# Another merge order of the same chains and another plan of PSUM banks in a two-layer kernel on eight cores

### Which function is being tuned?

```python
# x: (2, 2048, 256), float32
# layer 0, mixer (1) and SwiGLU
q, k, v = split(rms(x) @ w_qkv.T);  q = rms(q);  w = exp(rms(k))
y = sigmoid(q) * cumsum(w * v) / (cumsum(w) + 1e-06)
u, g = split(y @ w_swiglu.T)                       # 2 x 1024 wide
x = layernorm(x + (x + (u * silu(g)) @ w_out.T))
# layer 0, low-rank experts: top 2 of 6, rank 16
x = layernorm(x + x @ W_base + b_base + (x @ A_s) @ B_s + routed_experts(x))
# layer 1, mixer
conv = silu(causal_conv4(x @ in_proj.T));  dt = softplus(conv . dt_w + dt_b)
state = scan(s = exp(-dt * exp(A_log)) * s + dt * Bp * conv)
x = layernorm(x + ((Cp * state + Dp * conv) * sigmoid(x @ gate_proj.T)) @ out_proj.T)
# layer 1, experts: top 2 of 8 (176 wide) and a shared one (352 wide)
return layernorm(x + routed_swiglu(x) + shared_swiglu(x))
```

### What was edited?

The strings of `ORDER` and `BANKS` are replaced. Each chain has the same steps in the same sequence as before, and each engine's string the same number of each letter; how the chains are interleaved differs, from the first letter on. Nothing else is changed. The plan of banks still uses banks 2 to 7. The beginnings, middles and ends of the strings, cut:

```diff
 ORDER = {
-    "PE": ("AAAAAAAAABBABBBBBBBAAABBBBHHHAAHHAAAAAAHHAHHHHHBBHAHHHBBBBABBHABAHHHBHHHHHHHHBHHBBHHHLLHHHHLHHHLLHHA"
...
-           "HRRTHTHRRRRHHRRHHRHRLLHHHHHRLHRRRRHLHLHHHHHHHHHHTLTLTTHHLHTLLTRRLLLLRTTRRLHLLTHHHLRHRHHTLHLLLLRHHHHH"
-           "HHRRHHHHRRRRHHRRHHRHRHHHHRHHHRRRRHHHHHHHHHHHTTHHTTTTHHHHTHHHHTTHHHHTHHHHHHHHHHHHHHHHTHHHHHHHHHHHHHHH"
+    "PE": ("BBAAAAAAAAABBBABBBBAAABBBBHHHAAHHAAAAAAHHAHHAHHHHHHAHBBAAHHHHBBBBBBHHHBHBHHHHHHHBHHBBAAHHHHLHHLHHHHH"
...
+           "HHRRTTHRRRRHHRRHHRHHRHHLLHHHHHRLHRLLRRHRHHLHLHHHHHHLHTTTTLLHTTRRLLLRLRRTTLLHHTHRHRLLHHRHHTHHHHRRHHHR"
+           "RRRLHLLLLHHHHHRRRRHHHHHHRHRRRRHHHHHHHHHHHHHTTHHHTTTTHHHHTHHHHTTHHHHTHHHHHHHHHHHHHHHHTHHHHHHHHHHHHHHH"
            "HHHHHHHHHHHHHHHHHHH"),
-    "ACT": ("AWWWWAAWBAAAAWAAAAWAABBWWBBBBBWBBBWBBAWAWAAAWWAAAAABAABBBBHHAAHBHHAAAABBBAAABABBHHAABWBHHWWHHWBWBBWB"
+    "ACT": ("BAWWBBWAAWWAAAAAWAAAWAABWBBWBBBBBBBAWAAAAWWWAAAAWAWAABBBBBHHAHABHHAAABAAABBAAAABBHHBWHHWHHAWBBWHHAAH"
...
-    "DVE": ("WAWWWAAWWBWWBBWAWAAAWAWAAAAAAABAAAABBABWBWBBBBBBABHBAAHBBBWBWWHBHBWAHBWAAAHAWWWAAAAHWAAABHAAAALABBBL"
+    "DVE": ("WBAWWBWAAWBWWWWAWAAAAAAAAAAABWAAAABBABWBWWBBBBBBABHBABAHBBWBWWHAHAAAWHABWHWAABHBAAWAAAAAAAHAWLBWLWHH"
...
-    "POOL": ("ABAAABBBAAAAAHHABBBBBHAHAHBHBHBHLHAAHAHAHAHBBHBBBHHALAARBLBBHHHHHABBAHHBBHAAABRLHRHAALALHHHHHHAAAARH"
+    "POOL": ("BAAAABBBAAAAAHHABBABBAHBHHHHBHBAABAAHALHHHHHHHBBBABBAARLBLHBAABHHHHBBHHAAHRBBABRLHHLHLAAHAHHHHAAAARB"
...
-    "SP": ("AWWWBWWLRWWWABWWWAWWWBABLRLRTT"),
+    "SP": ("BAWWWWWLRWWWABWWWAWWBWALBRLRTT"),
 }
-BANKS = ("2345672345672345672345672345672345672343567352647352647352647352647352645732645732645726457264576245"
+BANKS = ("2345672345672345672345672345672345672345672345672345672345672345672345672345647235647235647236472364"
...
```

More of the change, by code:

```diff
@@ L138 @@
 ORDER = {
-    "PE": ("AAAAAAAAABBABBBBBBBAAABBBBHHHAAHHAAAAAAHHAHHHHHBBHAHHHBBBBABBHABAHHHBHHHHHHHHBHHBBHHHLLHHHHLHHHLLHHA"
-           "AHHHHAAAAALALHBBHAHLABBBBBBBHBLLAHLLBAALLBHHHBLLLLHRRHHLHLHLRHHHRRHHLLHHHHHRHHRHHHRHHLLAAHLAAALLALAL"
-           "RRALARRRRLALHRRHRHRHAHAAHLLRHRRRHRHHLLLLHHHHHHLHHHLLLHBBHHLHRRLLBBRLLBRRRHBBBBHHRBHRHHHHRRBHBBHHHHHH"
-           "HRRTHTHRRRRHHRRHHRHRLLHHHHHRLHRRRRHLHLHHHHHHHHHHTLTLTTHHLHTLLTRRLLLLRTTRRLHLLTHHHLRHRHHTLHLLLLRHHHHH"
-           "HHRRHHHHRRRRHHRRHHRHRHHHHRHHHRRRRHHHHHHHHHHHTTHHTTTTHHHHTHHHHTTHHHHTHHHHHHHHHHHHHHHHTHHHHHHHHHHHHHHH"
-           "HHHHHHHHHHHHHHHHHHH"),
@@ L151 @@
-    "DVE": ("WAWWWAAWWBWWBBWAWAAAWAWAAAAAAABAAAABBABWBWBBBBBBABHBAAHBBBWBWWHBHBWAHBWAAAHAWWWAAAAHWAAABHAAAALABBBL"
[L152 to L157, removed]
+    "PE": ("BBAAAAAAAAABBBABBBBAAABBBBHHHAAHHAAAAAAHHAHHAHHHHHHAHBBAAHHHHBBBBBBHHHBHBHHHHHHHBHHBBAAHHHHLHHLHHHHH"
+           "HHLALLAAAAAAHHALBBHLHABAABLBBBBHBHLLHHBHHLLLLBHBRLLBHHHLLRHHLRHLLLLHRRHHHHRHRHHHRHHHHRRAHRRRLLRHLRRL"
+           "LLHLRRLHAHLRLRRRRHAAAAAAHAHLLHAHLLALAHHAHHHLHHHBBLHLHLLBBBBBLBBLRRLLBLHRHHRRRHHHHRHRHHHHRRBHBBHHHHHH"
+           "HHRRTTHRRRRHHRRHHRHHRHHLLHHHHHRLHRLLRRHRHHLHLHHHHHHLHTTTTLLHTTRRLLLRLRRTTLLHHTHRHRLLHHRHHTHHHHRRHHHR"
+           "RRRLHLLLLHHHHHRRRRHHHHHHRHRRRRHHHHHHHHHHHHHTTHHHTTTTHHHHTHHHHTTHHHHTHHHHHHHHHHHHHHHHTHHHHHHHHHHHHHHH"
+           "HHHHHHHHHHHHHHHHHHH"),
@@ new lines @@
+    "ACT": ("BAWWBBWAAWWAAAAAWAAAWAABWBBWBBBBBBBAWAAAAWWWAAAAWAWAABBBBBHHAHABHHAAABAAABBAAAABBHHBWHHWHHAWBBWHHAAH"
+            "HABABBABBBWHBBBABAAWWAHHAAHWWHHBWWHHAAWHHBBBBHHLLHHBHHLHABBBLAABAABABAAAALBBHLABBAAAABBBBBBABHHBAAAH"
+            "HLLHHLLLLLLLBLLLRBBLLHHBLLRBBHLHRLLLLBBBRHHHHRAABHRBABHHHRRAHHRRRRRLRLRRRRLRRLLRRLHHARRRRRAAAAAAAAAH"
+            "AHLLHHLLLALLLAAHHAALLAHHLHLLBBLAAAAABLLBBBBBBLBBBLRRLLLHRHHRHRHHRHHHBHHBBBBHHRRHBHHRRRBRRBRRBRRBBRRH"
+            "RHHHRRHLLHHRLHHRLRRRHHLHHLHHTTHTTTTTTLTLTRRLLLLLLRLLLLTTRHLHRLHTRHHHTLLHRRHHRRRRRRLRRHLLHRRRRHHLRRLH"
+            "HRHRRHRRHHHHHHTTHHTTTTTTTTHHHTTHHHHHHHHTHHHHTHHHHHHHHHHHHHHHH"),
@@ new lines @@
+    "DVE": ("WBAWWBWAAWBWWWWAWAAAAAAAAAAABWAAAABBABWBWWBBBBBBABHBABAHBBWBWWHAHAAAWHABWHWAABHBAAWAAAAAAAHAWLBWLWHH"
+            "BBBLBWHAWHLBBHBBAABBBWHBLHBBLBWHBWLLLLLLLLLLLLLBRARBRAAABALRHAAAALAAALALAAALAHBHLLBBBBLLLLLLLHBBLBBL"
+            "LLBLLRBBHLBBLLLLLRLBBBHLRLRLLRRRRRLRRRRRLLHLRLLLLHRLLRLRLRLHARBHRRLLARRRRLRLRRRHRRRRRLLLLLLLLLLLLLRL"
+            "RRRRRRHLALLLRLRRRRLRRLRRRHRLRLAAAAALLLALHLALLLALAHAAAAAALLHALABBLRRRRLRLLLLLRRLRRLBLLLHRLRLRRRRLRRRR"
+            "RRLRLHLRLBBBHBHRHRRRBRBBBHBRRBBHBRRBBHBBRRRRRLRRRLRRRHRRLHLRHRRRRLRLHHLLLLLLRLRLRLRLLRLRRLRHRRLRHRHT"
+            "TLLLTLTTTRLRLRRTTTTRTRLLLLTTLRLRLRRTTRRLRRRRRRLRLLTLHTLTTRTHTTTTTTTTTRTHRLRHRHLLLLRRLHHRRRRRRRRRHRHR"
+            "LRLLLLHRLHLLRRRRLLRLHLHHHRRRRRHRRHRHRRHRRHTTHTTTTHHTTTHHTTTTTTTHTHHHTTTHTHTTTTHTTTTTTTTHTHHHHHHHHHHH"
@@ L158 @@
             "HHHHHHTTTT"),
-    "POOL": ("ABAAABBBAAAAAHHABBBBBHAHAHBHBHBHLHAAHAHAHAHBBHBBBHHALAARBLBBHHHHHABBAHHBBHAAABRLHRHAALALHHHHHHAAAARH"
-             "BHBBHRHHRHHHBBBBLHHHHHHHHTLTTTLRTHHRHRHHHHHHHHHTTTTHTHTHHHHHHHHHHHHHHT"),
-    "SP": ("AWWWBWWLRWWWABWWWAWWWBABLRLRTT"),
-}
-BANKS = ("2345672345672345672345672345672345672343567352647352647352647352647352645732645732645726457264576245"
[L164 to L167, removed]
+    "POOL": ("BAAAABBBAAAAAHHABBABBAHBHHHHBHBAABAAHALHHHHHHHBBBABBAARLBLHBAABHHHHBBHHAAHRBBABRLHHLHLAAHAHHHHAAAARB"
+             "BBHHRHHHRHHHBBBBLHHHHHHLHHLTTTTRTHRHRHHHHHHHHHHTTTTHTHTHHHHHHHHHHHHHHT"),
@@ new lines @@
+    "SP": ("BAWWWWWLRWWWABWWWAWWBWALBRLRTT"),
+}
+BANKS = ("2345672345672345672345672345672345672345672345672345672345672345672345672345647235647235647236472364"
+         "7236472536472536472536472536472536472536472345762345762345762345762354235273645642567432567432567432"
+         "5674325674325674256375634757247254673254673254673267327326732673276326726226726543726543726543726543"
+         "7653675326745326745326745326767456372456327475467352467352467352467352467352473524673524673524673524"
+         "673524673")
```

### What does the profiler show before the change?

How to read it: one execution, slowest core, us unless ns; L and a number is a source line. 1 busy time by engine, 2 the same in 40 slices (tenths; PEclk the granted TensorE clock), 3 DMA queues, 4 the chain that set the end, 5 groups by cost and what they waited for, 6 DMA issues and landing times.

```text
span 433.2 us, 7618 instructions; the slowest of 8 cores (422.8 to 433.2 us)
## 1 busy us (share of the span) xinstructions
PE 377.5 (87%) x2616; PEld 264.9 (61%) x2616; DVE 318.6 (74%) x920; ACT 305.4 (71%) x654; POOL 147.8 (34%) x200
## 2 busy tenths in 40 slices
PE   1754998899999999999997989979898899999884
PEld 0542876587756655675556677566667666656762
DVE  3688666977769975669799599982968978386633
ACT  4896999998569874585986765957665786464432
POOL 1245453356521257413214224331063032024223
PEclk9985788778888888899999899977699999699968
DMA  7960287000020000010000000000000000000100
GB/s 179 323 208 26 77 237 223 19 2 0 26 73 2 1 2 0 2 48 3 26 0 0 2 2 1 26 1 2 0 2 0 3 2 0 2 1 2 39 2 13
DMA packets 7135, 17.01 MB, mean 39 GB/s; under 512 B 648, under 2 KB 5384, under 8 KB 6584
## 3 DMA queue, kind: packets, MB, share of 16 engines
q1 hardware_dynamic: 7096, 16.52, 13.0%
HBM read 16.00 MB, written 0.52 MB: 38 GB/s over the span
## 4 chain that ended last, share of the span: by engine, by line
PE 51%; ACT 17%; DVE 16%; issue 6%; DMA 5%; POOL 5%; SPq 0%; POOLq 0%; DVEq 0%; ACTq 0%
PE bank L642 15%; PE bank L644 14%; PE bank L643 14%; ACT L926 6%; DMA pj<-in_wpack_dram 5%; PE bank L849 3%; DVE X L1427 3%; DVE drive L1474 2%; PE bank L660 2%; ACT X L1094 2%; ACT hTh L1037 1%; DVE drive L1468 1%; POOL hTl L1601 1%; ACT pj L1090 1%; ACT sg L1028 1%
## 5 line engine op out<-in xcount | busy, mean ns | idle before, releaser
L1601 POOL TENSOR_TENSOR hTl<-sg,hTh 128x256 f16<-128x256 f32 (+5 forms) x76 | 62.0, 819 | 182.2 <-ACT hTh L1037 182.2
L926 ACT ACT_TABLE_LOAD x60 | 77.0, 1283 | 17.6 <-PE bank L644 13.5
L642 PE MATMUL bank<-yTh,Wh 128*128 128x256 f16 (+1 forms) x192 | 67.2, 350 | 5.6 <-POOL yTl L1591 3.3
L644 PE MATMUL bank<-yTh,Wl 128*128 128x256 f16 (+1 forms) x192 | 67.3, 350 | 0.0
L643 PE MATMUL bank<-yTl,Wh 128*128 128x256 f16 (+1 forms) x192 | 67.3, 350 | 0.0
L642 PE MATMUL bank<-Wh,hTh 128*128 128x256 f16 (+1 forms) x184 | 53.3, 290 | 6.8 <-POOL hTl L1601 6.4
L1028 ACT ACTIVATE sg<-bank 128x256 f32<-128x256 f32 (+5 forms) x76 | 32.4, 428 | 37.1 <-PE bank L644 34.0
L1380 DVE SCALAR_TENSOR_TENSOR sg<-bank,sg 128x256 f32<-128x256 f32 (+5 forms) x76 | 35.9, 474 | 29.3 <-PE bank L644 20.3
L643 PE MATMUL bank<-Wl,hTh 128*128 128x256 f16 (+1 forms) x184 | 53.1, 289 | 0.0
L644 PE MATMUL bank<-Wh,hTl 128*128 128x256 f16 (+1 forms) x184 | 53.0, 288 | 0.0
L1427 DVE SCALAR_TENSOR_TENSOR X<-pj,sm,X 128x256 f32<-128x256 f32 (+1 forms) x72 | 42.3, 608 | 3.8 <-ACT X L1094 2.8
(11 more groups left out here) (187 smaller groups left out, 949.6 us busy)
## 6 DMA issues: line engine op xcount, KB each, us to landing
xa<-in_x_dram SPq DMA_DIRECT2D x8, 256.0 KB, 3.2
drive<-in_wpack_dram SPq DMA_DIRECT2D x2, 1024.0 KB, 10.4
mine_y<-in_wpack_dram SPq DMA_DIRECT2D x1, 1024.0 KB, 12.8
tok<-in_x_dram SPq DMA_DIRECT2D x4, 256.0 KB, 8.2
pj<-in_wpack_dram SPq DMA_DIRECT2D x1, 1024.0 KB, 15.4
tok<-in_x_dram SPq DMA_DIRECT2D x2, 512.0 KB, 5.1
X<-in_wpack_dram SPq DMA_DIRECT2D x1, 1014.0 KB, 16.0
pj<-in_wpack_dram SPq DMA_DIRECT2D x1, 896.0 KB, 6.4
```

The lines of the kernel that those rows point to most:

```text
L642: pe.matmul(dst, lhs[0], rhs[0], start=first, stop=False, skip_group_check=True)
L644: return pe.matmul(dst, lhs[1], rhs[0], start=False, stop=last, skip_group_check=True)
L926: act.preload_act_table_set(functions)
L1601: pool.tensor_tensor(hTl[0:m, n % HR, 0:cols], sg_of(which, u, i)[0][0:m], hTh[0:m, n % HR, 0:cols], ALU.subtract).then_inc(h_lo, 1)
```

### How long did it take before?

| | |
|---|---|
| time, median of 3 runs | 435.95 us (434.07 to 436.59) |
| profiled execution: its time | 435.0 us |
| its span on the slowest core | 433.2 us |
| spans of the eight cores | 422.8 to 433.2 us |
| mean granted TensorE clock of the cores | 0.876 to 0.954 |
| busy: PE / DVE / ACT / POOL | 377.5 / 318.6 / 305.4 / 147.8 us |
| chain that ended last, by engine | PE 51%, ACT 17%, DVE 16%, issue 6%, DMA 5%, POOL 5% |
| ScalarE table loads | 60, 77.0 us, 1283 ns each |

### Faster or slower?

| | before | after |
|---|---|---|
| time, median | 436.27 us | 421.06 us |
| profiled execution: time / span | 435.0 / 433.2 us | 422.57 / 420.8 us |
| spans of the eight cores | 422.8 to 433.2 us | 411.5 to 420.8 us |
| PE busy on the slowest core | 377.5 us | 360.0 us |
| mean granted clock of the cores | 0.876 to 0.954 | 0.928 to 0.951 |

A forecast was written before the change was run, and what follows sets the result against it. The prediction took TensorE to bound most of the kernel, with 377.5 us busy and some 56 us idle. From 435.95 us, 2 us gained in middle waits and almost nothing elsewhere gave 434.0 us, between 425 and 442 us 8 times in 10.

The forecast's parts named there:

- Direction: Whole kernel: faster by over 0.5% with chance 0.44, within 0.5% with 0.25, slower by over 0.5% with 0.31.
- TensorE bounds most of the kernel, what can move is its idle time: Whole kernel: TensorE's 377.5 us of products stay; only its idle time, some 56 us of the span, can move.
- the 60 table loads: ScalarE: table loads stay near 60, worth at most a few microseconds of ScalarE.
- A third of 11.5 us, less what new waits take: 2 us gained: Middle: waits for the hidden tile's low half (6.4 us) and convolved X (5.1 us) partly filled, 2 us gained.
- Longer or shorter only with the granted clock: Whole kernel: TensorE's 377.5 us of work changes length only if the granted clock does; no size given.
- The last second-mixer step three places earlier gives the tail nothing: Tail: the last second-mixer step on TensorE stands three places earlier, with no gain that could be named.
- The start: Start: first wait fixed at 6.4 us, weights wait up about half a microsecond, transposes fit in; nothing to 0.5 us lost.
- The other side: Engine crossings: TensorE set behind VectorE or ScalarE, waits grow by half, 5 us, to 441 us; slower had chance 0.31.

### Why was the prediction wrong: the idle time that the order removed, and the clock behind it?

The prediction was 434.0 us, between 425 and 442, against a kernel before of 435.95 us; measured were 421.06 us against 436.27 us (ratio 0.9648, 0.9583 to 0.9714).

**The main cause.** The new interleaving takes idle time from TensorE behind crossings with VectorE, ScalarE and GpSimd; the rest of the gain is fewer microseconds at half clock, and it came with the new plan of banks. On the traces of cores without a stretch at a granted clock of 0.81, idle time went from 70.0 us (mean of four cores before) to 60.8 us (mean of eight after), and TensorE's busy time, for the same matmuls, from 359.0 to 354.0 us; spans from 428.9 to 414.7 us. By this count about two thirds are waits and a third is clock. The same count for the other kernels that were run, means per core in us, each from one profiled execution, tells the two apart ("plain plan" is one in which each claim takes the bank whose tile is read first):

| kernel | span | TensorE idle | TensorE busy | mean clock |
|---|---|---|---|---|
| before (4 cores) | 428.9 | 70.0 | 359.0 | 0.936 |
| after (8 cores) | 414.7 | 60.8 | 354.0 | 0.942 |
| old interleaving, plain plan (4 cores) | 426.8 | 70.3 | 356.6 | 0.939 |
| new interleaving, plain plan (8 cores) | 419.8 | 62.1 | 357.7 | 0.928 |
| new interleaving up to 148 us, old behind (8 cores) | 426.1 | 70.4 | 355.7 | 0.938 |
| old interleaving up to 148 us, new behind (8 cores) | 421.3 | 63.9 | 357.3 | 0.935 |

With plain plans on both sides the interleaving took 8.2 us of idle time away and no busy time. The new plan instead of the plain one, under the new interleaving, took 1.3 us of idle and 3.7 us of busy time. Most of the idle time went between 148 and 240 us: 11.5 us there before, 4.5 us after. A second estimate, which leaves still more to the waits: over all executions the span of such a core falls by some 3 us for each 0.01 of mean clock (a straight line through the spans); at a clock of 0.935 the line gives 429.1 us before (108 spans) and 417.2 us after (30 spans), so 12 us come from interleaving and banks at like clock, and some 3 us are the mean clock, 0.933 before and 0.942 after.

**Direction, and "TensorE bounds most of the kernel, what can move is its idle time": right.** No instruction was removed and the 60 table loads stayed at 77.0 us, as said.

**"A third of 11.5 us, less what new waits take: 2 us gained": the step that failed.** The term was idle time and it was mis-sized: 9.2 us, not 2. It was built from two groups of waits on the slowest core, those for the low half of the hidden tile and for the convolved X. On cores without a stretch at 0.81 these two together fell from 13.7 to 10.1 us, about as much as a third of 11.5 us. The rest came from groups that the sum left out: the waits for the low half of y fell from 3.3 to 0.2 us, those for the gate parts from 7.3 to 4.7 us, those for a bank that ScalarE still read (`sg`) from 1.9 to 0.2 us. The 3.3 us for y stood in the profile of the slowest core too; others it did not show. That core had run at a granted clock of 0.81 for most of 45 to 186 us, and slow running hid its waits: 55.7 us of idle time, where cores at full clock had 69 to 71 us. The widest wait behind 60 us on core 0, 4.05 us for the gate parts of unit 1, does not exist on the core that was read (its rows from 150 to 200 us show 49.31 busy of 50 us), and it is one that the new order removes.

**"Longer or shorter only with the granted clock": said, and not priced.** The sum had no term for it. Behind 60 us a core fell to half clock 7.4 times before and 4.8 times after (means of eight cores), for 37 and 30 us. That this costs time was shown by the old order with 98 unread products put into five idle places: 13.5 us faster (422.3 us, ratio 0.968), its cores at a mean clock of 0.961 to 0.969 and with 14 us at half clock behind 60 us. The Trainium skill, page "TensorE: Matmul & The Clock Gate", section "HAM oscillation — how this bites in real kernels", describes gaps between bursts of matmuls that send the array back to its slow clock, with a cost beyond the gap itself. The traces agree: behind the 4.05 us gap at 156.8 us the clock of core 0 fell to 0.5 for 6.8 us.

**"The last second-mixer step three places earlier gives the tail nothing": too narrow.** The gain behind 300 us came from elsewhere. The last scan of the second mixer ended at 389.6 us before and at 373.7 us after (medians of the cores), 16 us earlier, and the kernel ended about as long behind it in both (41.1 and 39.8 us).

**The start: right within its size.** The first wait was 6.4 us for the normed x before and 7.1 us after; at 142.7 us core 0 had done nearly the same share of TensorE's work (28.5% of the columns before, 28.9% after), and up to 60 us TensorE was idle for 26.3 and 26.5 us. With the new order up to 148 us and the old one behind it the kernel took 431.6 us (3.8 us faster), and the other way round 428.8 us (ratio 0.9837, 7.1 us, interval 4 to 10 us): most of the interleaving's gain lies in the later part, and the 3.8 us of the start show as busy time of TensorE (355.7 us against 359.0), with idle time as before (70.4 against 70.0 us).

**The plan of banks was not in the sum at all.** The new order with a plan by a plain rule took 424.73 us, 3.7 us more than with the new plan; the old order with a plan by that rule took 433.65 us, 2 us less than with the old one. The plain plan's cost mostly comes through the clock: in the new order the cores' mean clock was 0.930 with the plain plan and 0.942 with the new one, and at like clock the two differ by 1 us. On core 0 it starts with 2.2 us of waits at 301 and 306 us for a bank that ScalarE still read, which the new plan spares; that these tip the clock later on is argued from the order in time and was not tested alone.

**The other side** (some waits growing by half, 441 us) did not happen as a whole. Several waits did grow: on cores without a stretch at 0.81, those of products whose wait a scan input of the second mixer (L1468) ends from 0.8 to 3.8 us, those for the transposed x (L1400) from 0.5 to 2.5 us, some others by about 1 us each. All that grew sums to 9.8 us and all that shrank to 19.0 us; the 9.2 us are the net.

### What carries over to other kernels?

Before idle time is summed from a profile, look at the granted clock of every core and take a core at full clock: one that runs slower has less idle time to show, and an order change then looks smaller than it is. Sum all groups of waits, not the two largest. Where TensorE is busy for most of the span, as here for 86%, and its clock falls behind gaps, price a gap at more than its length: here each 0.01 of mean clock was worth 3 us, and filling five gaps with unread products, issued ahead of the wait that makes the gap, was worth nearly as much as the whole re-ordering (13.5 against 15 us).

### What did the runs show of the hardware that was not expected?

- The granted clock had a third value besides 1.0 and 0.5. Cores 2, 3, 6 and 7 of the profiled execution before stood at 0.81 for most of 45 to 186 us; it came and went with the execution. The Trainium skill, page "TensorE: Matmul & The Clock Gate", Part 1, tells of a peak-current limiter that holds a die at 13/16 of the clock once three of its cores run dense matmuls; the value agrees (0.81), but here two cores of a die showed it and the other two did not.
- What 0.81 costs is not the same everywhere. In the old kernel such cores ended at 427.4 to 433.2 us, hardly later than the others (422.8 to 432.1 us), since their idle time shrank by as much; in the old kernel with 17.4 us of added products they ended at 437 to 442 us against 425 to 430 us, and in one execution of the changed kernel two cores with a mean clock of 0.89 ended at 427 to 428 us against 413 to 417 us.
- A gap far shorter than 4.05 us also stood ahead of a fall of the clock: on core 0 of the kernel before TensorE was idle for 1.14 us up to 127.8 us, its only idle time in the 6 us before the clock fell to 0.5 at 129.1 us.
- Small VectorE steps were stretched while GpSimd worked: the subtraction at 158.37 us took 1.12 us, ending with a GpSimd subtraction that ran from 158.31 to 159.46 us, where the same step after the change, with GpSimd idle, took 0.17 us. The last three steps of that row took 1.8 us longer than after the change, within a TensorE wait of 4.05 us. On core 7 of the same execution, where GpSimd was idle from 160.43 to 162.72 us, the same three took 0.17, 0.17 and 0.18 us. Over all eight cores no such 128x16 step without a GpSimd instruction beside it took over 0.18 us (269 of them), while 60 of the 115 with one took over 0.25 us. No run took GpSimd's work away. The rows of GpSimd on core 0 in the kernel before, then of VectorE on core 7:

```profile
158.31 1.15 POOL L1601 TENSOR_TENSOR hTl<-sg,hTh 128x512 f16<-128x512 f32 x1 [1.28 <-ACT hTh L1037]
159.42 1.29 POOL L1591 TENSOR_TENSOR yTl<-kqv,yTh 128x256 f16<-128x256 f32 x2
```

```profile
161.78 0.17 DVE L1178 TENSOR_TENSOR rest<-small,parts 128x16 f32<-128x16 f32 x1
161.99 0.17 DVE L1181 CAST parts<-rest 128x16 bf16<-128x16 f32 x1
162.19 0.18 DVE L1184 TENSOR_TENSOR parts<-rest,parts 128x16 bf16<-128x16 f32 x1
```
